# Rounding of the next pair's value blocks on GpSimd: from chunks 10 to 17 of each item to chunks 15 to 21

### What is the reference?

```python
q = _fq_sym(q, axis=-1)          # rounded to 127 steps
k = _fq_sym(k, axis=-1)
v = _fq_sym(v, axis=2)           # one scale for each column of v
attn = jnp.einsum('bhqd,bhkd->bhqk', q, k)
attn = jax.nn.softmax(attn.astype(jnp.float32), axis=-1)
attn = _fq_unsigned(attn, axis=-1)               # rounded to 255 steps of the row's maximum
out = jnp.einsum('bhqk,bhkd->bhqd', attn, v)
...
x = x + _L0_xattn_ref(_layernorm(x), ctx_2048, ...)
x = x + _L0_ffn_ref(_layernorm(x), ...)
```

### What does the change do?

In every item the first block's three steps stand behind the widening of chunks 15, 16 and 17 instead of 10, 11 and 12, and the second block's behind that of chunks 19, 20 and 21 instead of 15, 16 and 17 (LP is 9). The blocks, their sources and their waits are the same.

```diff
                     pair, sd, tile = place(s, b, side, u)
                     for j in range(VG):
-                        at = LP + 1 + j * 5
+                        at = LP + 6 + j * 4
                         if c == at:
                             scale_block(m * 2 + u, pair, sd, tile, j)
                         if c == at + 1:
                             lift_block(m * 2 + u, j)
                         if c == at + 2:
                             round_block(m * 2 + u, sd, tile, j)
```

### What did one profiled run look like?

How to read it: one execution, slowest core, us unless ns; L and a number is a source line. 1 busy time by engine, 2 the same in 40 slices (tenths; PEclk the granted TensorE clock), 3 DMA queues, 4 the chain that set the end, 5 groups by cost and what they waited for, 6 DMA issues and landing times.

```text
span 7221.5 us, 209590 instructions
## 1 busy us (share of the span) xinstructions
PE 6402.2 (89%) x59278; PEld 3721.7 (52%) x60277; DVE 6347.6 (88%) x12042; ACT 5893.4 (82%) x10343; POOL 5421.0 (75%) x5955
## 2 busy tenths in 40 slices
PE   4776799999999999999989999999899999983999
PEld 3665355555554555555545554555455555542776
DVE  3999899999999999999999999999999999993111
ACT  2222599999999999999999999999999999992222
POOL 0554598989998999889989998999899989980000
PEclk9888799999999999999999999999999999995999
DMA  2999666566556556655565566556655665552000
GB/s 75 252 264 246 149 117 120 114 133 116 116 116 132 117 117 114 133 118 116 113 130 117 117 114 134 116 116 113 130 118 119 112 135 116 116 115 58 3 3 3
DMA packets 2774704, 859.89 MB, mean 119 GB/s; under 512 B 2631094, under 2 KB 2750502, under 8 KB 2774310
## 3 DMA queue, kind: packets, MB, share of 16 engines
q1 hardware_dynamic: 2774438, 856.68, 58.2%
HBM read 125.66 MB, written 79.54 MB: 28 GB/s over the span
## 4 chain that ended last, share of the span: by engine, by line
ACT 35%; PE 22%; issue 18%; DVE 9%; ACTq 2%; SPq 1%; POOL 1%; DMA 1%; DVEq 0%; POOLq 0%; another core or an unknown queue 0%
ACT R L944 34%; DVE MX L1149 8%; PE PS L707 6%; PE PS L717 5%; PE PS L812 4%; PE PS L828 3%; PE PS L726 2%; ACT OA L926 1%; ACTq L943 1%; SPq L455 1%; PE PS L820 1%; POOL RB L570 1%; DMA VS<-v_values 0%; ACTq L926 0%; PE PS L791 0%
## 5 line engine op out<-in xcount | busy, mean ns | idle before, releaser
L1149 DVE TENSOR_REDUCE MX<-PS 128x1 f32<-128x482 f32 (+1 forms) x9653 | 5546.2, 646 | 129.2 <-PE PS L707 128.7
L944 ACT ACTIVATE R<-PS,BS 128x1024 uint8<-128x1024 f32 (+1 forms) x4600 | 5395.3, 1197 | 155.7 <-PE PS L717 143.6
L570 POOL TENSOR_SCALAR RB<-X 128x1024 bf16<-128x1024 uint8 x4600 | 4752.3, 1049 | 612.5 <-PE PS L726 372.2
L707 PE MATMUL PS<-arena,QP 128*128 128x482 bf16 (+1 forms) x9653 | 3505.8, 370 | 152.8 <-DVE MX L1149 75.3
L717 PE MATMUL PS<-arena,QP 128*128 128x512 bf16 (+1 forms) x8201 | 2512.5, 378 | 123.9 <-issue 98.5
L726 PEld LDWEIGHTS PS<-VB,RB 128*128 128x128 bf16 x36800 | 1578.6, 96 | 1061.8 <-ACT OA L926 244.4
L726 PE MATMUL PS<-VB,RB 128*128 128x32 bf16 x36800 | 1635.4, 177 | 204.4 <-ACT OA L926 165.2
L707 PEld LDWEIGHTS PS<-arena,QP 128*128 (+1 forms) x9653 | 914.7, 96 | 1041.8 <-DVE MX L1149 613.5
L717 PEld LDWEIGHTS PS<-arena,QP 128*128 (+1 forms) x9200 | 661.3, 97 | 794.9 <-ACT R L944 563.7
L944 ACT ACTIVATION_READ_ACCUMULATOR R<-PS,BS 128x1 f32 x4600 | 979.8, 213 | 0.0
L1265 DVE SCALAR_TENSOR_TENSOR VS<-PS,VS 128x176 f32<-128x176 f32 x234 | 93.8, 401 | 418.1 <-ACT VS L972 418.1
(11 more groups left out here) (115 smaller groups left out, 2309.9 us busy)
## 6 DMA issues: line engine op xcount, KB each, us to landing
k_parts<-arena SPq DMA_DIRECT2D x45, 1024.0 KB, 5.4
X<-R SPq DMA_TRANSPOSE x2300, 3.0
VS<-v_values SPq DMA_DIRECT2D x45, 576.0 KB, 5.9
arena<-k_parts SPq DMA_DIRECT2D x44, 526.0 KB, 3.9
arena<-k_parts SPq DMA_DIRECT2D x40, 578.5 KB, 4.1
arena<-in_ctx SPq DMA_DIRECT2D x45, 512.0 KB, 6.2
v_values<-arena SPq DMA_DIRECT2D x45, 512.0 KB, 6.9
QP<-q_parts SPq DMA_DIRECT2D x9, 800.0 KB, 5.3
```

Of the source, the lines that this page charges most:

```text
L570: pool.tensor_scalar(RB[h][:, :].rearrange("w (b j q) -> w b j q", b=4, j=2), TT[s][:, at:at + CH // 2].bitcast(U8).rearrange("w (b q j) - ...
L707: nc.tensor.matmul(bank(4 + i % 3)[:, 0:n], QP[:, bass.ds(qb, P)], KT[:, side * NK + at:side * NK + at + n], start=True, stop=True).then_i ...
L944: nc.scalar.activation(R[k % RING][:, at:at + w], bank(2 * slot, 2)[:, 0:w], ACT.Exp, bias=BS[:, u, 0:1], scale=BS[:, u, 1:2], accum_out=Z ...
L1149: nc.vector.tensor_reduce(MX[:, par * DA + d:par * DA + d + 1], ap, axis=A_AXIS, op=ALU.max).then_inc(a_used, 1)
```

### How fast was the old version?

| | us |
|---|---|
| median of 3 runs (lowest to highest) | 7215.86 (7215.35 to 7224.93) |
| the profiled execution | 7223.36 |
| its span in the trace | 7221.5 |
| TensorE busy, matmul | 6402.2 (89%) |
| VectorE busy | 6347.6 (88%) |
| ScalarE busy | 5893.4 (82%) |
| GpSimd busy | 5421.0 (75%) |

### What happened to the run time?

The edit hardly moved the run time (-0.21%).

| | before | after |
|---|---|---|
| median, us (17 runs each) | 7216.96 | 7201.34 |
| lowest to highest, us | 7209.64 to 7226.38 | 7193.64 to 7206.29 |
| span of the profiled execution, us | 7221.5 | 7204.5 |
| ratio after / before, 95% interval | | 0.9979 (0.9972 to 0.9986) |

The change makes the kernel 0.21% faster, about 15.6 us. The busy times stay as they were (GpSimd 5421.0 us before, 5423.9 us after). These are the waits of the attention loop after the change, 812 to 6490 us, in the view of the earlier trace rows: total us, times, longest us. The loop ends earlier than before, and so does the window.

The account below looks back on a forecast made before the run. GpSimd was taken to bound the loop only at changes of pairs, with TensorE waiting behind it. Winning 0.8 of its 24.2 us wait, about 20 us, off 7216.96 us gave 7196 us, range 7180 to 7212 us.

Parts of the forecast that it names:

- the 0.2% at which the forecast divided its chances: Whole kernel: faster by over 0.2% had chance 0.60, within 0.2% 0.35, slower by over 0.2% 0.05.
- The wait goes wholly: First scaling at changes of pairs: five widenings, about 5.3 us, cover the longest wait; the 24.2 us go almost wholly.
- 0.8 of the wait, 20 us, lies on the path: Changes of pairs: 0.8 of GpSimd's 24.2 us is won, about 20 us, all on the path as TensorE waits too.
- What remains is the transposes' lateness: Changes of pairs: loads in the same queue make transposes late, so part of some waits stays; widening waited 56.1 us.
- 49.6 us as the ceiling: TensorE's value products at changes of pairs: 47 waits for widened bytes, 49.6 us, the most that could be won.
- The way to the other side: Last rounding delays loads and transposes 2 us at eight pairs, blocks use up ring's lead: about 7232 us; slower 0.05.
- the ring's lead: Near each item's end, later blocks would use up the lead in widened tiles; part of the about 7232 us case.

### Why was the prediction right?

The kernel was forecast at 7196 us (7180 to 7212), about 20 us faster, and took 7201.34 us, 15.6 us less than before. The gain of 0.21% has an interval of 0.14 to 0.28%, which holds both sides of the 0.2% at which the forecast divided its chances.

**The main cause.** GpSimd, which widens the attention bytes for TensorE's value products, stood still at each change of pairs until all six loads of the next pair's values had landed, 24.2 us in 8 waits. The change asks for them five chunks later; after it, they have landed 3.0 to 4.1 us before they are asked for, at all eight places. Three runs show that this wait is the gain, but for a small rest. With the blocks moved in the first item of each pair alone the kernel took 0.9975 of the time before, the whole gain, and with them moved in all other items 0.9999. With the blocks left in their old place and the first one waiting only for the load that holds its columns, it took 0.9979, as the change does. The seven periods, from one item's output to the next, that span a change of pairs got 18.8 us shorter by that, and 20.4 us by the change.

**The wait goes wholly: right.** The forecast was that five widenings of 1.05 us are as long as the longest wait, so that the wait would vanish. After the change the scaling waits for no load at all. The trace before shows how late the values land: at one change of pairs SyncE's row of the last, small load (8 KB) ends 5.4 us before the wait for the six ends (4369.97 to 4375.39 us). That row lasts 0.43 us; from issue to landing such a load takes 4.1 us (median of nine), and one of the large ones 5.9 us. The Trainium skill, "Perfetto Trace Analysis", section "DMA Instruction — HWDGE (DVE, Sync)", says that the profiled row of such a DMA leaves the data movement out; this trace agrees.

**0.8 of the wait, 20 us, lies on the path: right in size.** The seven periods that span a change of pairs fell from 232.05 to 211.62 us, by 20.4 us, for the 21.4 us of the waits that lay in them. The eighth wait, 2.8 us, lies in the very first item, which won nothing: it took 0.5 us more, and GpSimd waited 4.2 us for transposes in that stretch, for which no such wait was listed before. Change by change the gain is not the wait. At the four changes with waits of 3.2 to 5.1 us, 1.5 to 3.6 us were won; where the wait was 5.1 us, 3.5 us were won, and GpSimd now waits 1.6 us for a transpose there, the loss for which the forecast had taken off a fifth. At the three with a wait of 1.7 us, 2.7 to 3.1 us were won, more than the wait; why is not shown. So that the sums agree so well is in part luck.

**What remains is the transposes' lateness: right, with its cause.** After the change a period that spans a change of pairs still takes 30.23 us, against 28.26 us of the others. Without the loads of the values it takes 28.50 us, and GpSimd's waits for transposes in the seven periods, 36.5 us after the change, are 18.7 us. So the loads make most of the lateness; that it is because they share the queue, as the forecast said, is not shown apart from the DMA engines and SyncE's issuing, which they share too. One reading was too wide: the forecast put all 56.1 us of such waits before the change at the changes of pairs, where only 27.2 us of them lie. The DMA view before, around one change of pairs (3636 to 3672 us; the last number is the median in us from issue to landing), shows the transposes beside the loads:

```profile
VS<-v_values SPq DMA_DIRECT2D x5, 576.0 KB, 6.0
QP<-q_parts SPq DMA_DIRECT2D x1, 800.0 KB, 5.2
X<-R SPq DMA_TRANSPOSE x11, 5.1
```

A transpose lands after 5.1 us there (median), and after 3.0 us over the whole kernel.

**49.6 us as the ceiling: mis-sized.** The forecast took the waits of TensorE's weight loads for widened bytes as what could be won at most. Before the change the seven periods that span a change of pairs were longer than ordinary ones by 4.9 us each, 34 us in sum; that was the loss. The waits summed to 49.6 us before and 56.0 us after, while the loop got 20 us shorter: the later ones are 86 waits of at most 2.1 us. With the blocks moved in the first items alone, the sum was 49.5 us, as before the change, at the whole gain.

**The way to the other side did not come about.** It was that the pair's last rounding, four chunks later now, holds back the next loads. It ends 0.4 to 2.7 us ahead of them at the seven changes of pairs, where some 2 us had been forecast, and the loop shows no wait of SyncE's queue for it. The forecast worked from a change with 12.6 us of room; at five of the seven there were 5.4 to 6.8 us, so it was closer than it seemed. Nor does the later place use up the ring's lead: ordinary items take 28.263 us after the change and 28.261 us before it.

### What carries over to other kernels?

A wait put into the stream of an engine that serves a pipeline stops what stands behind it: here 5.14 us at the scaling became 4.85 us at TensorE. Put the wait as late as its result allows, or make it wait only for the part of the load that it reads, which won as much here. Judge a stall by the period of the loop with and without it, not by the sum of the waits that a profile lists: moving the blocks in 24 of 25 items changed one of those sums, GpSimd's waits for the ring, by 90 us (372.2 to 282.6) and the time not measurably. And look at the rare item: one in 25 held the whole gain, measured with the blocks moved in that item alone.

### What was not expected of the hardware?

The transposes and the large loads are issued by the same engine, and the transposes pay: without the five large loads of each pair, the periods that span a change of pairs shrink from 30.23 to 28.50 us, near the 28.26 us of the others, though GpSimd still waits 3.13 us for a transpose in one of them. A transpose takes 5.1 us to land beside the loads and 3.0 us over the whole kernel (medians before the change).
